# Feed-forward stage: TensorE's down tiles and first-product chunks in threes, the maximum's spread over 128 rows

## What was changed

The round's order on TensorE goes from "two tiles, maxima, chunk, spread, chunk, then tile and chunk in turn" to "three tiles, maxima, chunk, spread, two chunks, three tiles, three chunks". `gmx` and `gdg`, which hold the maxima for the spread, get 128 partitions instead of two, with zeros below; in the rounds of the stage the spread takes all 128 rows of ones. ScalarE's function gets bounds, but its calls pass the whole range, so its order stays.

```diff
-        gmx = sb("gmx", [2, 1])
-        gdg = sb("gdg", [2, 2])
+        gmx = sb("gmx", [P, 1])
+        gdg = sb("gdg", [P, 2])
...
+            dve.memset(gmx[:], 0.0)
...
-                    dve.tensor_scalar(gdg[:], ident[0:2, 0:2], gmx[:], None, ALU.mult).then_inc(gm_v, 1)
+                    dve.tensor_scalar(gdg[:], ident[:, 0:2], gmx[:], None, ALU.mult).then_inc(gm_v, 1)
...
-                pe.matmul(PS[:, 7, P:P + n], onesf[0:n, :], gdg[:] if n == 2 else gmx[0:1, :], start=True, stop=True).then_inc(g_pe, 1)
+                if q < FG:
+                    pe.matmul(PS[:, 7, P:P + n], onesf[:], gdg[:] if n == 2 else gmx[:], start=True, stop=True).then_inc(g_pe, 1)
+                else:
+                    pe.matmul(PS[:, 7, P:P + n], onesf[0:1, :], gmx[0:1, :], start=True, stop=True).then_inc(g_pe, 1)
...
             for q in range(FG - 1):
                 if q > 0:
-                    down(q - 1, 0)
-                if q > 1:
-                    down(q - 1, 1)
+                    for t in range(3):
+                        down(q - 1, t)
                 maxima(q)
                 ffn_up(q + 1, 0)
                 spread(q)
                 ffn_up(q + 1, 1)
-                if q == 1:
-                    down(q - 1, 1)
-                for t in range(2, FT):
-                    if q > 0:
+                ffn_up(q + 1, 2)
+                if q > 0:
+                    for t in range(3, FT):
                         down(q - 1, t)
-                    ffn_up(q + 1, t)
+                for j in range(3, 6):
+                    ffn_up(q + 1, j)
                 if q + 2 < FG:
                     ffn_turn(q + 2)
```

More of the change, by code:

```diff
@@ L723, in _, with ffn_y1 @@
             attention(0, 0)
-            def ffn_y1(q):
-                for j in range(6):
+            def ffn_y1(q, lo, hi):
+                for j in range(lo, hi):
                     c, u = j // 2, j % 2
@@ L737, in ffn_gelu @@
                 act.activation(YH[q % 2][:, c, :], Y1[q % 2][:, c, :], ACT.Gelu, scale=qs[:, 0:1]).then_inc(ge_a, 1)
-            ffn_y1(0)
+            ffn_y1(0, 0, 6)
             ffn_hi(1)
             for q in range(FG - 1):
-                ffn_y1(q + 1)
+                ffn_y1(q + 1, 0, 6)
                 ffn_gelu(q, 0)
```

## The computation

```python
def _quantize_activations_groupwise(x):
    n = x.shape[0]
    gs = n // NUM_GROUPS                       # 16 // 5 = 3 images
    xq = jnp.zeros_like(x)
    for g in range(NUM_GROUPS):
        ag = x[g * gs:(g + 1) * gs]
        gamma = jnp.max(jnp.abs(ag))
        xq = xq.at[g * gs:(g + 1) * gs].set(jnp.clip(ag * QB / (gamma + EPS), -QB + EPS, QB - EPS))
    return xq
...
h = gelu(_bitlinear(x, W1, b1))                # 96 -> 384, W1 as signs, quantized by its maximum
out = _bitlinear(h, W2, b2)                    # 384 -> 96, again quantized by its maximum
t = t + out
```

## The kernel as it stood

| what | value |
|---|---|
| median of 3 runs | 840.55 us |
| span of the profiled execution | 835.3 us |
| PE busy in the span | 756.0 us (91%) |
| DVE, ACT, POOL busy | 552.5, 449.0, 559.8 us |
| feed-forward stage with its tail | about 80 us to 165 us |
| down tiles (line 1557) there | 360 matmuls, 30.3 us, mean 340 ns |
| chunks (lines 1528, 1529) there | 24 and 24 matmuls, 15.1 and 11.9 us |
| ScalarE waiting for chunks (line 731) | 31.2 us in 20 waits |

### Its profile

How to read it: one execution, slowest core, us unless ns; L and a number is a source line. 1 busy time by engine, 2 the same in 40 slices (tenths; PEclk the granted TensorE clock), 3 DMA queues, 4 the chain that set the end, 5 groups by cost and what they waited for, 6 DMA issues and landing times.

```text
span 835.3 us, 28108 instructions
## 1 busy us (share of the span) xinstructions
PE 756.0 (91%) x10887; PEld 611.6 (73%) x10887; DVE 552.5 (66%) x1569; ACT 449.0 (54%) x817; POOL 559.8 (67%) x889
## 2 busy tenths in 40 slices
PE   3996877889899999969997899999979998999996
PEld 2665655777668888858885688888868875888886
DVE  5787645579747665757886266666778872666654
ACT  3674544457654545438775454545446655544441
POOL 5676324455297788777766478877767884888765
PEclk9698655789999999989999999999979999999999
DMA  6710000002231111000002011101000011111030
GB/s 150 150 13 18 1 1 1 2 3 51 59 77 30 30 57 30 3 1 2 0 1 76 1 34 56 30 28 31 3 0 3 0 30 30 37 53 29 28 88 21
DMA packets 39514, 26.24 MB, mean 31 GB/s; under 512 B 27499, under 2 KB 32348, under 8 KB 39412
## 3 DMA queue, kind: packets, MB, share of 16 engines
q1 hardware_dynamic: 38444, 24.46, 11.6%
q10 hardware_dynamic: 968, 0.38, 0.2%
HBM read 7.92 MB, written 1.57 MB: 11 GB/s over the span
## 4 chain that ended last, share of the span: by engine, by line
PE 72%; DVE 11%; POOL 6%; issue 5%; ACT 4%; POOLq 0%; DVEq 0%; ACTq 0%
PE PS L1811 22%; PE PS L1783 9%; PE PS L1784 8%; PE PS L1787 4%; PE PS L1495 3%; PE PS L1557 3%; PE PS L1887 3%; PE PS L1920 2%; PE PS L1900 2%; PE PS L1528 2%; PE PS L1930 2%; POOL H L558 2%; PE PS L1911 1%; DVE X L1291 1%; PE PS L1605 1%
## 5 line engine op out<-in xcount | busy, mean ns | idle before, releaser
L769 ACT ACTIVATE H<-PS,B 128x512 f32<-128x512 f32 x288 | 175.3, 689 | 160.1 <-PE PS L1787 160.1
L1811 PEld LDWEIGHTS PS<-M,H 128*64 128x64 f32 x4608 | 192.4, 137 | 21.7 <-issue 12.8
L1811 PE MATMUL PS<-M,H 128*64 128x96 f32 x4608 | 205.2, 248 | 1.9 <-DVE X L1291 1.9
L1291 DVE SCALAR_TENSOR_TENSOR X<-PS,G,X 128x96 f32<-128x96 f32 (+1 forms) x384 | 121.8, 318 | 123.9 <-PE PS L1811 113.6
L497 POOL TENSOR_TENSOR XN<-X,mean 128x384 f32<-128x384 f32 x56 | 47.5, 849 | 49.4 <-PE PS L1495 49.2
L1783 PE MATMUL PS<-XH,M1h 128*128 128x512 f32 x192 | 77.6, 404 | 0.0
L1784 PE MATMUL PS<-FHL,M1l 128*128 128x512 f32 x192 | 75.8, 395 | 0.0
L487 POOL TENSOR_TENSOR msum<-stats 128x4 f32<-128x4 f32 (+1 forms) x61 | 16.0, 262 | 88.1 <-DVE stats L960 76.0
L523 POOL TENSOR_TENSOR PF<-G,B 128x1536 f32<-128x1536 f32 x24 | 66.2, 2757 | 10.2 <-DVE G L1282 10.2
L531 POOL TENSOR_TENSOR ex<-euler,dl 128x16 f32<-128x16 f32 x24 | 69.8, 2910 | 0.3 <-DVE dl L1255 0.2
L501 POOL TENSOR_TENSOR rs<-ve,half 128x4 f32<-128x4 f32 (+1 forms) x61 | 65.6, 1075 | 4.8
(11 more groups left out here) (250 smaller groups left out, 1678.3 us busy)
## 6 DMA issues: line engine op xcount, KB each, us to landing
FHL<-XH SPq DMA_DIRECT2D x36, 192.0 KB, 2.5
FHL<-XL SPq DMA_DIRECT2D x36, 64.0 KB, 2.1
X<-XH SPq DMA_DIRECT2D x12, 192.0 KB, 2.5
raw<-L_ffn_w SPq DMA_DIRECT2D x3, 576.0 KB, 5.1
M<-L_ffn_w SPq DMA_DIRECT2D x3, 576.0 KB, 5.1
XH<-XL SPq DMA_DIRECT2D x24, 64.0 KB, 1.9
out<-X SPq DMA_DIRECT2D x8, 192.0 KB, 2.4
X<-x SPq DMA_DIRECT2D x3, 384.0 KB, 5.9
```

The costliest lines, as they stand in the source:

```text
L769: act.activation(H[p][:, c, :], bank(UB[c]), ACT.Gelu, bias=B1[e][:, c:c + 1]).then_inc(gelu_a, 1)
L1291: ins = dve.scalar_tensor_tensor(xt(g, t), bank(4 + t % 2)[:, e * C:(e + 1) * C], G[:, t, e:e + 1], xt(g, t), ALU.mult, ALU.add)
L1811: ins = pe.matmul(Y[rows, x * C:(x + 1) * C], H[p][:, j, t * P + rows.start:t * P + rows.stop], M2[e][:, j, :], start=c == 0, stop=c == CH ...
```

## A guess before measuring

TensorE's stretch, alternating with a ScalarE - VectorE chain, was taken to bound the feed-forward rounds. 840.55 - 0.5 (q=1) - 2.4 (q=2) - 2.0 (q=3) - 0.3 (spread) = 835.35 us; predicted 835.3, range 832.5 to 838.8.

## Timing with the edit

Change in run time: -1.3%.

The changed kernel took 830.27 us (median of 4 runs, 828.15 to 835.36); the kernel before took 841.25 us in the runs beside it (median of 4, 839.64 to 848.53). The ratio is 0.9871, 95% interval 0.9825 to 0.9916, so about 11 us less, between 7 and 15.

A forecast was written before the change was run, and what follows sets the result against it.

The forecast's parts named there:

- q=1, all together: Feed-forward round q=1: two tiles ahead delay the first chunk by 1.7 us, the rest is shorter, copies pace last chunks: -0.5 us.
- q=2, fewer entries and one tile moved into idle time: Round q=2: fewer switches save 1.3 us, a tile filling TensorE's wait for the maximum saves 1.1 us: -2.4 us.
- q=3, the same, less a later first chunk: Round q=3: TensorE has no such wait for the maximum, and the first chunk comes about 0.4 us later: -2.0 us.
- spread over 128 rows: Spreading the maximum over 128 rows in the feed-forward stage: counted at -0.3 us in all.
- the clock: TensorE's granted clock: if held at 0.50 in 100.3:104.8 and attention's opening, 3.5 and 4 us are lost, about 843 us; slower 0.07.
- what bounds the stage: Feed-forward stage: TensorE's stretch, then a ScalarE - VectorE chain of about 5.4 us, sets the round; shortening the stretch shortens it.
- the price of the order by itself: Per round, four entries on each side become one: 0.30 us per chunk entry, 0.13 per tile entry, 1.3 us.

## Afterwards

### Why the forecast had the direction right and the size wrong

The change puts TensorE's down tiles and chunks in runs of three where they took turns, moves tiles ahead of the maxima, and spreads the maximum over 128 rows. The forecast was 835.3 us with a range down to 832.5; measured were 830.27 us against 841.25, ratio 0.9871 (0.9825 to 0.9916). A round q, for q=1 to q=3, is counted from its first down matmul to that of the next round; TensorE's stretch is its work from the round's first chunk to the last.

The main cause: the change shortens TensorE's stretch, which the last copy and the Gelus of ScalarE, and through them the next round, wait for, and it does so twice. It takes out work and waits, and the granted clock rises before the stretch ends. In the profile the three rounds went from 49.37 to 39.91 us.

| where the 9.46 us come from | forecast | read from the two traces |
|---|---|---|
| q=1, all together | 0.5 us | 2.5 us |
| q=2, fewer entries and one tile moved into idle time | 2.4 us | 2.8 us, with the spread |
| q=3, the same, less a later first chunk | 2.0 us | 2.8 - 0.5 = 2.3 us, with the spread |
| spread over 128 rows | 0.3 us in all | in the rows above, about 0.4 us in q=2 |
| clock in the stretches of q=2 and q=3 | nothing | 1.1 + 0.9 us |
| q=2, first down matmul to first chunk | nothing | 0.3 us |
| waits for ScalarE's copies in q=2 and q=3 | nothing | -0.2 - 0.2 us |

The 2.8 us and the clock's 1.1 and 0.9 us are estimates from rows. The stretch of the kernel before took 10.85 us in q=2 and in q=3, all at half clock. That of the changed kernel would take 2.72 us to the run of tiles, 3.08 us for the run and 0.62 + 5 x 0.32 us for the last three chunks, 8.02 us, each as read at half clock; it took 6.88 and 7.14 us, because the clock was up for the last chunks.

**Right: what bounds the stage, in the main.** The forecast said that TensorE's stretch, followed by ScalarE and VectorE, sets the round. With the change the three rounds became shorter by 2.5, 4.0 and 3.0 us, PE's busy time in them by 2.5, 3.7 and 3.4, and the other engines' work stayed. One part of the path was another than it said: from the transposes behind q=1's last chunk to the first chunk of q=2 the chain goes through GpSimd and then VectorE, 7.15 us before and after, and not through ScalarE in 5.4 us. It starts right behind TensorE's stretch all the same, so a shorter stretch moves it too, and the tile that was moved ahead is done while it runs.

**Right: the price of the order by itself.** The forecast took 0.30 us for each entry from a tile into a chunk and 0.13 us for each entry into a tile, three fewer of each per round, and one tile that fills the wait before the maxima: 2.4 us in q=2 and 2.0 in q=3. The rows give 2.8 and 2.3 with the spread's share in them. The two tiles ahead in q=1 were to delay its first chunk by 1.7 us, and it came 1.7 us later (3.44 against 1.75 us behind the first down matmul). With the new order and the old spread the three rounds were 0.3, 2.9 and 1.6 us shorter, 4.8 us in all against the forecast's 4.9, and that kernel's ratio was 0.9947 (0.9913 to 0.9982), 838.53 us against 842.0. That close match of the sum is luck: these rounds hold a clock that rose later in q=1 and earlier in q=2 and q=3 than before. With TensorE's waits filled by unread matmuls, so that both kernels stood at clock 1.00, order and spread together were worth 0.88 us in q=3 and 1.90 us in q=1.

The Trainium skill, "TensorEngine Tiling (Array Packing)", section "Key Properties", says that changing the tiling mode, not just the tile, drains the engine. By that rule a down matmul with 64 columns of weights and a chunk with 128 cannot follow each other freely, and the trace agrees in that the first chunk matmul behind a tile costs more, 0.62 us against 0.32 at half clock, 0.37 against 0.17 at full clock. How much of it is the mode no run here shows: a chunk behind the spread over 128 rows, which like it has 128 columns of weights, still took 0.53 us.

**Mis-sized: the spread.** The forecast had 0.3 us in all for the spread over 128 rows. In q=2 the two passes took 0.22 us instead of 0.51, and the chunk behind started with 0.53 instead of 0.62: 0.38 us. In q=3 the wide spread waited for VectorE's product and took 0.58 us; yet with the new order and the narrow spread the way from maxima to run was 3.42 us there, against 3.02. So against the narrow spread in the same order it is about 0.4 us in each of these two rounds. Alone, in the old order, it could not be told from nothing: ratio 0.9967 (0.9912 to 1.0021).

**The step that failed: the clock.** The forecast kept it at 0.50 in q=2 and q=3, left it "as before" in q=1, where it had risen near 100 us, and spoke of a change in it only as a danger. It moved the other way. This was worth 2.0 us in q=2 and q=3, and most of the 2.0 us by which q=1 gained more than forecast go with a rise 4.0 us into the round where before it was 6.9; 2.9 us at full instead of half clock are by estimate 1.5 us:

| kernel | moment of the rise in q=1, from the first down matmul | end of the stretch, q=2 and q=3 | rounds | time of the traced execution, and median |
|---|---|---|---|---|
| before | 6.9 us | 0.50 and 0.50 | 49.37 us | about 837.1, 841.25 us |
| order of before, wide spread | none (0.50 all through) | 0.50 and 0.50 | 52.09 us | 846.64, 838.35 us |
| three tiles ahead, then tile and chunk in turn | none (0.50 all through) | 0.50 and 0.50 | 47.57 us | 838.02, 836.79 us |
| new order, old spread | 8.6 us | risen just before the end, and 1.00 | 44.55 us | 839.42, 838.53 us |
| old count of tiles ahead, the rest in one run | 7.0 us | 0.97 and 1.00 | 42.99 us | 831.18, 834.80 us |
| the whole change | 4.0 us | 0.98 and 0.93 | 39.91 us | 832.26, 830.27 us |

In q=2 and q=3 the rise goes with the order. The three of these kernels that alternate tile and chunk there end both rounds at half clock; the three with a run of 36 or more down matmuls in the middle end them at a risen clock. One more pair says the same: with the waits filled in both, the clock was at 0.50 from 108.5 us on in q=2 in the old order and did not come back in 10.9 us of alternation; in the new order it fell at 109.4 us, behind the wait at the same place, and was back by 113.1 us, at the end of the run of down tiles. PE was busy 10.94 of 11.00 us in the alternating stretch before and stayed at half clock all the same; why a run of down tiles is followed by the rise and the alternation is not, no run here tells.

In q=1 it is not shown that the change made the rise earlier. The kernel that has three tiles ahead and then alternates gives TensorE the same work in the same order up to 5.9 us into that round; the clock did not rise in it, where with the whole change it rose at 4.0 us, ahead of the run in the middle. That part of the traced gain may belong to the single execution.

The Trainium skill, "TensorE: Matmul & The Clock Gate", Part 1, says that the slow clock is the default and that activity releases it. That held here in the direction, and the rows add that the alternating stretches of q=2 and q=3, busy by their records (10.94 and 10.96 of 11.00 us), did not release it.

**How large it is.** From the new order with the old spread to the whole change the rounds lost another 4.6 us. Some 1.1 us are the spread's own; the other 3.5 us go with the clock, 1.9 of them in q=1 (14.09 to 11.93 us, rise at 8.6 against 4.0 us), the rest with an earlier rise in q=2 and a clock that was still up when q=3 began (its first 36 down matmuls took 1.93 against 3.15 us). An independent price: with the waits filled by unread matmuls, q=3 in the old order took 11.42 us at PEclk 1.00, against 16.28 us at 0.53 before; that kernel took 832.97 us against 843.58, ratio 0.9861 (0.9823 to 0.99). A little of the gain is taken back by ScalarE, whose copies of 0.58 us each pace the last chunks: in q=2 and in q=3 the first Gelu started 0.7 us behind the end of the last chunk, before 0.5 us.

**What stays open.** Whether the wide spread makes the rise earlier, or whether it is the moment of the particular execution. One execution of each kernel was traced, and the last column of the table shows how far some stand from their median: that of the old order with the wide spread is 8 us above, that of before 4 us below. So the rounds of two kernels that do not differ in the run in the middle are not to be compared to the microsecond. The product of the two parts' ratios is 0.9947 x 0.9967 = 0.991, the whole change's 0.9871, and the intervals overlap. How the 11 us of the medians split among the stage and what lies outside it is open too.

### What to carry to other kernels

Where TensorE alternates between kinds of matmul that don't overlap in their loading, group them: read the first of a kind against its follower in the chain (0.62 against 0.32 us) and count the entries. Read the granted clock by stretches before pricing: at 0.50 inside a stage that sets the time, the clock is a term of its own, and here an order priced at 5 us at half clock came with 9.5 us in its stage. A test of that term is to fill TensorE's waits with matmuls that nobody reads: here it was worth 1.4% on the old order and, on the new one, took the ratio from 0.987 to 0.975. And compare the clock of two kernels over several executions before you credit a change with it: two kernels with the same work and order up to that point had a rise 4.0 us into a round, and none.

### What the runs showed of the hardware that was not expected

- TensorE, busy 10.94 of 11.00 us while tile and chunk alternated, stayed at half clock. In the new order the clock rose at the end of a run of 36 down matmuls, 5.3 us into the stretch of q=2.
- Alternation does not by itself lower the clock: with the waits filled, q=1 and q=3 of the old order ran at 1.00 throughout.
- With the waits filled in the old order, a wait of 2.07 us before the maxima, behind 1.14 us of down matmuls, was followed by a chunk at half clock. Behind the waits that twelve unread matmuls of about 3 us filled, TensorE entered the next round at 1.00 each time.
- A spread of two columns directly behind a chunk took 0.22 us for its two passes over 128 rows and 0.51 over two. Over 128 rows its weight load began 0.32 us ahead of its matmul (108.31 against 108.63 us), over two rows only with it (113.50 us). Behind a down tile, in the last round, there was no gain: 0.52 against 0.51 us.
